# Spreading 29 early score products differently over the last projection block

### Which function is being tuned?

```python
B, S, _ = x.shape
c6 = jax.nn.silu(c) @ Wc + bc
sh_msa, sc_msa, g_msa, sh_mlp, sc_mlp, g_mlp = jnp.split(c6, 6, axis=-1)
xm = _modulate(_ln(x), sh_msa, sc_msa)
q = (xm @ Wq + bq).reshape(B, S, NH, DH)
k = (xm @ Wk + bk).reshape(B, S, NH, DH)
v = (xm @ Wv + bv).reshape(B, S, NH, DH)
q = q / DH
w = jnp.einsum('bqhc,bkhc->bhqk', q, k)
w = jax.nn.softmax(w, axis=-1)
y = jnp.einsum('bhqk,bkhc->bqhc', w, v).reshape(B, S, H)
x = x + g_msa[:, None, :] * (y @ Wo + bo)
xm2 = _modulate(_ln(x), sh_mlp, sc_mlp)
h = jax.nn.gelu(xm2 @ W1 + b1, approximate=False)
x = x + g_mlp[:, None, :] * (h @ W2 + b2)
```

### What does the change do?

Only the table for the last projection block changes. The entries behind its twelve products were 2 behind each of ten, then 3, then 6; they become 3 behind each of seven, 2 behind each of four, and none behind the last. The order of the entries, the two banks and all waits stay as they are. The transpose (entry 66) was the first entry behind the tenth product and becomes the first of the three behind the seventh.

```diff
         for k in range(BPB, NBLK):
-            counts = (0, 0, 0, 0, 2, 2, 2, 2, 2, 2, 2, 2) if k < NBLK - 1 else (2, 2, 2, 2, 2, 2, 2, 2, 2, 2, 3, 6)
+            counts = (0, 0, 0, 0, 2, 2, 2, 2, 2, 2, 2, 2) if k < NBLK - 1 else (3, 3, 3, 3, 3, 3, 3, 2, 2, 2, 2, 0)
             for m, count in enumerate(counts):
                 early_at[k, m] = range(at, at + count)
                 at += count
```

### What did one profiled run look like?

One profiled execution on the slowest core, in us unless ns is written; L12 is line 12 of the kernel. 1 busy time (PEld: TensorE's weight loads), 2 busy tenths in 40 slices (PEclk: granted clock), 3 DMA queues, 4 the chain that ended last, 5 costly groups with the idle time before them and its releaser, 6 DMA issues. The chain is left out here.

```text
span 2704.0 us, 37337 instructions
## 1 busy us (share of the span) xinstructions
PE 2665.7 (99%) x13497; PEld 1772.9 (66%) x13497; DVE 2007.0 (74%) x3291; ACT 1326.6 (49%) x2503; POOL 1900.4 (70%) x1114
## 2 busy tenths in 40 slices
PE   7999999999999999999999999999999999999998
PEld 5777755555555555555555555554778888888887
DVE  6556688888888888888888888886675765775754
ACT  2322267676676667667666766775221121121111
POOL 1000078989999999999999989996665565565553
PEclk9999999999999999999999999999999999999999
DMA  6555559999999999999999999984510210110000
GB/s 246 198 184 178 191 127 197 201 198 199 205 194 204 208 186 207 208 190 201 200 199 198 200 203 192 211 185 114 183 54 9 63 54 10 63 52 11 32 16 16
DMA packets 144819, 404.85 MB, mean 150 GB/s; under 512 B 20288, under 2 KB 37244, under 8 KB 116732
## 3 DMA queue, kind: packets, MB, share of 16 engines
q0 software_dynamic: 31104, 226.51, 41.9%
q1 hardware_dynamic: 100128, 166.28, 20.6%
q10 hardware_dynamic: 13404, 9.68, 1.3%
HBM read 114.33 MB, written 61.08 MB: 65 GB/s over the span
## 5 line engine op out<-in xcount | busy, mean ns | idle before, releaser
L1129 DVE TENSOR_REDUCE part_max<-shared_bank 128x1 f32<-128x512 f32 x1972 | 1207.1, 680 | 253.1 <-PE shared_bank L1258 253.1
L1098 ACT ACTIVATE probs<-s_bank 128x512 f32<-128x512 f32 x2048 | 1035.2, 625 | 357.0 <-PE s_bank L1274 354.0
L1285 PE MATMUL y_bank<-probs,vs 128*32 128x512 f32 x4096 | 494.1, 599 | 0.0
L930 POOL TENSOR_TENSOR first_sum<-probs 128x1024 f32<-128x1024 f32 x124 | 351.2, 2835 | 62.9 <-ACT probs L1098 62.7
L1716 ACT ACTIVATE h<-shared_bank,vecs 128x512 f32<-128x512 f32 x128 | 88.1, 689 | 564.4 <-PE shared_bank L1740 564.4
L1274 PE MATMUL s_bank<-late_parts 97*128 97x512 f32 x848 | 348.7, 413 | 1.0 <-ACT probs L1098 0.9
L945 POOL TENSOR_TENSOR wo<-probs 128x1024 f32<-128x1024 f32 x124 | 338.9, 3125 | 0.2 <-ACT probs L1098 0.2
L1258 PE MATMUL shared_bank<-late_parts 96*128 96x512 f32 x848 | 336.3, 397 | 0.9
L945 POOL TENSOR_TENSOR second_sum<-probs 128x1024 f32<-128x1024 f32 x126 | 324.4, 2808 | 8.7 <-ACT probs L1098 5.9
L930 POOL TENSOR_TENSOR half_sum<-probs 128x1024 f32<-128x1024 f32 x98 | 264.1, 2711 | 10.3 <-ACT probs L1098 9.6
L1285 PEld LDWEIGHTS y_bank<-probs,vs 128*32 128x32 f32 x4096 | 106.0, 109 | 238.1 <-issue 119.5
(11 more groups left out here) (211 smaller groups left out, 4824.0 us busy)
## 6 DMA issues: line engine op xcount, KB each, us to landing
first_sum<-wo POOLq DMA_DIRECT2D x62, 1024.0 KB, 9.4
half_sum<-second_sum POOLq DMA_DIRECT2D x49, 1024.0 KB, 13.1
half_sum<-first_sum POOLq DMA_DIRECT2D x49, 1024.0 KB, 7.6
half_sum<-half_sum POOLq DMA_DIRECT2D x18, 1024.0 KB, 10.3
late_plain<-in_x SPq DMA_DIRECT2D x16, 1024.0 KB, 6.8
q_parts<-qk_out SPq DMA_DIRECT2D x32, 512.0 KB, 3.2
k_parts<-qk_out SPq DMA_DIRECT2D x32, 512.0 KB, 3.4
late_parts<-q_parts SPq DMA_DIRECT2D x63, 256.0 KB, 11.7
```

The source lines that it names most:

```text
L930: pool.tensor_tensor(first_home(c)[:, hs, :], probs[:, 4 * c % RING, hs, :], probs[:, (4 * c + 1) % RING, hs, :], ALU.add).then_inc(first_ ...
L1098: act.activation(probs[:, tile % RING, h, :], s_bank[(HPG * tile + h) % 3][:, :], ACT.Exp).then_inc(p_done, 1)
L1129: v.tensor_reduce(part_max[:, i % 2, hs, c:c + 1], m_bank[ring.bank["max", i, n]][:, :], AX.X, ALU.max).then_inc(m_taken, 1)
L1285: last = pe.matmul(y_bank[h * DH:(h + 1) * DH, :], vs[:, t, h * DH:(h + 1) * DH], probs[:, tile % RING, h, :], start=(t == 0), stop=(t == ...
```

### How long did it take before?

| | before |
|---|---|
| median of 3 runs | 2704.95 us (2704.2 to 2706.19) |
| the profiled execution: its time, its span | 2706.12 us, 2704.0 us |
| TensorE, VectorE, ScalarE busy in the span | 99%, 74%, 49% |
| first matmul of the attention stage | 346.76 us from the start |
| TensorE busy from 36 to 40 us; granted clock from 40 to 44 us | 1.54 of 4.00 us; 0.70 |
| the same from 342 to 346 us; granted clock from 346 to 352 us | 2.32 of 4.00 us; 0.50 |
| granted clock, mean of the span | 0.997 |

### What did the forecast say?

The prediction took TensorE's instruction stream to set the pace, with nothing behind it absorbing delay. Waits 15.5 + entries 1.4 − 0.7 − 1.3 = +14.9 us, forecasting 2720.0 us, range 2715 to 2729; slower 92%.

### Faster or slower?

Run time went up by 0.81%.

The kernel takes 2727.58 us (median of 5 runs, 2726.23 to 2729.59), against 2705.27 us for the kernel before (5 runs, 2704.2 to 2706.57): 22.3 us slower, ratio 1.0081 with a 95% interval of 1.007 to 1.0092. The profiled execution took 2726.23 us, its span 2724.1 us, 20.1 us more than the span before.

A forecast was written before the change was run, and what follows sets the result against it.

The forecast's parts named there:

- The wait of the third entry: Last projection block: third entry waits for the first's maximum, 2.27 us in six groups, about 1.9 in the seventh, together 15.5.
- The end of the block: After the last product: the last value tile's store still bounds the end, about 344.7, so only 1.3 us is gained.
- The clock: TensorE working about 3.5 of every 5.8 us might lower its granted clock for some products: up to 10 us above the sum.
- six more entries: Six more entries ahead of the last product's end in the last projection block add 6 × 0.24 = 1.4 us.
- the third entry behind the eleventh product: Last projection block: the 0.7 us this entry lost before the change goes away.
- The way to no slowdown: VectorE takes the first maximum at once, each stall only 0.7 us: +4.3 us, 2709.3 us; within 0.2% given 6%.

### Why the prediction held its direction and range, and fell short in its sum

**The main cause.** The loss is TensorE's wait for a bank behind each of the first seven products of the last projection block, and the lower clock that comes with it. Two banks serve the entries, so the third one behind a product waits for the maximum of the first, and VectorE takes that maximum only behind the cast and subtract of the product's result. The waits for maxima and for the transposed row sum to 14.4 us of idle TensorE in the trace, and four of the products behind them ran partly at half clock. Of the 21.6 us by which the stretch from the block's first entry to attention grew, the waits make 15.5 us and the clock 6.0. With four banks for these entries, and nothing else changed, the kernel took 2706.71 us beside 2707.06 us for the kernel before (ratio 0.9999, 0.999 to 1.0009): the 22 us were gone.

**The wait of the third entry: right.** The forecast was 2.27 us for each of six groups and 1.9 us for the seventh, 15.5 us together. The trace has the third entry 2.49 us behind the second in the six, where back to back it would be 0.24, so 2.25 us each. In the seventh, whose first entry is the transpose, it is 2.30 us, where the trace before has 0.32 from the second entry to the next matmul (334.31 to 334.63), so 1.98 us: 15.5 us together. The row that the forecast read as that of the seventh product, with the first entry at 327.80 and its maximum at 329.79, belongs to the eighth; behind the seventh the trace has the same 1.99 us (324.54 to 326.53), so nothing hung on it. That VectorE keeps to the order of its program, and takes the first maximum late for that reason alone, was shown by reading that entry ahead of the cast and subtract: the first six waits fell from 2.1 us idle to 0.55 each and the loss to 6.35 us. The Trainium skill, "PSUM — Partial Sum Buffer", section "Engine vs sequencer instructions", says that VectorE's queue is strictly first in, first out and that matmuls run in program order. The trace agrees: VectorE stood idle until 304.52, though the first score product was over by about 304.0, and yet the maximum starts only at 305.59, as the subtract that started at 304.98 leaves the engine.

**The end of the block: right.** A gain of 1.3 us was forecast, since the store of the last value tile ends the block even when no maximum follows the last product. From the copy of that tile to attention's first matmul the trace has 4.87 us before and 3.61 us after: 1.26 us. The kernel in which VectorE read the first entry ahead of the cast and subtract bears it out: there the last store took 3.0 us to landing instead of 2.0, and this part was 4.58 us.

**The clock: the step that failed.** The prediction counted the products behind the waits at full clock, 14.9 us in the sum, and put the clock only into the range, as up to 10 us that might come on top. It came: in four of the six windows between third entries the granted clock averaged 0.75 to 0.77. From the third entry to the next product's first entry these four took 4.67, 4.62, 4.68 and 4.57 us, against 3.14 us at full clock, 6.0 us together. When the idle time was filled with matmuls that nobody reads, the clock stayed at 1.00 and the stretch from the block's first entry to attention fell by 6.0 us, with the third entries still 2.49 us behind the second ones. The Trainium skill, "TensorE: Matmul & The Clock Gate", section "A second HAM failure mode: psum-queue depth-cycling", tells of a kernel that cycles through PSUM banks, idles briefly between groups of matmuls, and so keeps falling back to half clock. This trace agrees, with 2.1 us idle ahead of each group and 0.63 us matmuls among those of 0.40. The sign was already in the profile before: 1.68 of 4 us idle at the end of that same block, and a clock of 0.50 right after. It belonged in the likeliest case. That the range held was in part luck, as no row stood behind the 10 us: matmuls at half clock start 0.43 us apart here (312.82 to 313.25) and 0.23 at full clock, so all 84 of the seven products at half clock would have cost about 16 us by this estimate, and the time would have left the range.

**A small term left out.** At full clock it is 3.14 us from a waiting entry to the first entry behind the next product, and 3.02 us in the kernel before, where nothing waited (324.78 to 327.80): 7 x 0.12 = 0.8 us. The matmul right behind a gap lasts 0.50 us there, against 0.40 otherwise.

**The sum by what was measured.** Waits 15.5, half clock 6.0, slower starts behind the gaps 0.8, six more entries 1.4, less 0.7 for the third entry behind the eleventh product and 1.3 at the end: 21.7 us. The trace has 21.6 us from the block's first entry to attention, and the medians differ by 22.3 us.

**The way to no slowdown: not what happened, and priced too low.** The prediction's case for it was VectorE taking the first maximum at once, each wait then 0.7 us and the time 4.3 us longer. VectorE did not do so by itself. Made on purpose, this order gave six waits of 0.7 us (1.18 us from the first to the third entry, less 0.47), a seventh of 0.3 us behind the transpose, and a kernel 6.35 us slower. The case had missed the slower starts behind the gaps (0.1 us each) and about 1 us at the block's end, where the last store landed late. The stretch from the block's first entry to attention shows 5.5 of the 6.35 us.

### What carries over to other kernels?

Before moving reads of a rotating buffer among other work, count how many are issued in a row against the number of banks, and find in the reading engine's program what stands ahead of the read that frees the first: one entry over the number of banks cost that whole chain here, 2.25 us, each time. When a forecast makes TensorE idle a few tenths of its time in a regular pattern, price its products at the lower clock too, from a stretch of the same profile that shows it. Before spreading such work at all, look for banks that lie unused in that stage: two of them made the same table cost nothing here, and gain nothing that stands out from the noise either (0.35 us), since six more entries ahead of the last product's end cost 1.4 us of the 2.0 us saved elsewhere (0.7 for the third entry behind the eleventh product, 1.3 at the end).

### What did the runs show of the hardware that was not expected?

The fall of the clock was not the same behind equal waits. The first two windows with 2.1 us of idle TensorE stood on either side: the one from 306.33 us ran at 1.00, the next at 0.76, then 0.77, 1.00, 0.75 and 0.77. And 49 matmuls whose result nobody reads made the block 6.0 us shorter, by keeping the clock at 1.00.
